# A GNN layer with a routed FFN on one core: projections of three blocks in three passes, one-hot placing of three blocks in two parts, and a new order of steps for the last blocks

### What does this kernel compute?

```python
def _L0_gnn_ref(nodes, edge_index, W, b_w, a, b_a):      # N = 625 nodes, D = 512, 20000 edges
    h = nodes @ W + b_w
    s_dst, s_src = h @ a[:512], h @ a[512:]
    e = leaky_relu(s_dst[dst] + s_src[src] + b_a, 0.2)
    w = jnp.exp(e)
    alpha = w / segment_sum(w, dst, N)[dst]
    return segment_sum(alpha[:, None] * h[src], dst, N)

def _L0_ffn_ref(x, Wr, br, W1, b1, W2, b2):              # E = 8 experts, H = F = 512
    probs = softmax(xt @ Wr + br); G = max(probs); idx = argmax(probs)
    h1 = relu(einsum('nh,ehf->nef', xt, W1) + b1)
    eo = einsum('nef,efh->neh', h1, W2) + b2
    return G * eo[idx]

x = x + _L0_gnn_ref(layernorm(x), edge_index, ...)
x = x + _L0_ffn_ref(layernorm(x), ...)
```

### What does the change do?

Blocks 2 to 4 are projected in float32r: x is the high part `xnT_hi` and the low part `xnT_lo`, W is `wg_hi` and `wg_lo`, and three products of four are summed. ScalarE writes the high parts, VectorE the low ones. ScalarE also takes the means of blocks 2 to 4 and the sums of squares, which VectorE's `block_stats` gave before. The high and low parts of W lie partly in weight slot 3, so expert 3's weights are loaded later. In placing, both experts share one matmul of 256 columns; blocks 1, 2 and 4 go in two float32r passes (high and low part of the row, times the one-hot), blocks 0 and 3 in float32. The low part is made on GpSimd for blocks 1 and 2 and on VectorE for block 4. The sum of squares of block 3's second normalisation moves to ScalarE. `choose(3)` now stands behind `add_gnn(4)`; the slot comes ahead of the gate. The copy of the placed rows is split between ScalarE and VectorE, and in the expert loop VectorE's `split_w2` and `add_b2` stand in another order. `test_windows` stands one batch later, its flag is read three batches later.

```diff
-BEFORE_ORDER = 5
 EVICT_AT = {3: (0, 1), 8: (2,), 9: (3,), 10: (4,), 11: (5,), 12: (6,)}
-SMALL_AFTER = 7
-STATS_AT = {1: 2, 2: 3, 4: 4}
+SMALL_AFTER = 10
+FULL = 2
+LOW_X = (4, 7, 8)
+LOW_W = 5
...
+IN_PARTS = (1, 2, 4)
+SQUARED = 3
 WBUF = 4
...
+        xnT_hi = over("xnT", KB * FULL * BP, "xnT_hi", [128, KB, N - FULL * BP])
+        xnT_lo = over("wt_fill", ROW + 3, "xnT_lo", [128, KB, N - FULL * BP])
+        slot3 = (WBUF - 1) * KB * D
+        wg_hi = [over("w2_sb", slot3, "wg_hi0", [128, KB, HW0]), over("w1_sb", slot3, "wg_hi1", [128, KB, HALF])]
+        wg_lo = [ctx.enter_context(nc.sbuf_tensor("wg_lo0", [128, KB, HW0], F32R)),
+                 over("w1_sb", slot3 + KB * HALF, "wg_lo1", [128, KB, HALF])]
...
-            for e in range(WBUF):
+            for e in range(WBUF - 1):
                 load_weights(0, e)
             sp.wait_ge(wt_done, NG)
             sp.dma_start(b2_bc, b2.partition_broadcast(128)).then_inc(b2_loaded, 16)
+            load_weights(0, WBUF - 1)
...
                         in_=xs[:, e, 0:D], in_offset=None, bounds_check=token_bound,
                         oob_is_err=False).then_inc(out_written, 16)
+            def low_row(b):
+                pool.wait_ge(xn_hi_ready, IN_PARTS.index(b) + 1)
+                nc.gpsimd.tensor_tensor(xn_lo[:, b, :], xn[:, b, :], xn_hi[:, b, :].bitcast(F32),
+                                        ALU.subtract).then_inc(xn_lo_ready, 1)
             pool.wait_ge(fill_stored, 16)
             inv_std2(0)
-            for b in range(NB):
-                if b + 1 < NB:
-                    inv_std2(b + 1)
-                scatter_rows(0, b)
+            inv_std2(1)
+            scatter_rows(0, 0)
+            low_row(1)
+            inv_std2(2)
+            scatter_rows(0, 1)
+            low_row(2)
+            inv_std2(3)
+            scatter_rows(0, 2)
+            inv_std2(4)
+            scatter_rows(0, 3)
+            scatter_rows(0, 4)
             scatter_out(0)
...
+            def mean_of(b):
+                if b == NB - 1:
+                    act.wait_ge(x_loaded[b], 32)
+                else:
+                    act.wait_ge(x_loaded[b], 16)
+                nc.scalar.activation(xn[:, b, :], rows[:, b, 0:D], ACT.Copy, scale=1.0 / D,
+                                     accum_out=mean_a[:, b:b + 1]).then_inc(mean_a_ready, 1)
             def centre(b):
...
+            def squares_of(b):
+                act.wait_ge(xn_ready, b + 1)
+                nc.scalar.activation(hx[:, b, H0:HXW], xn[:, b, :], ACT.Square,
+                                     accum_out=square_sum[:, b:b + 1]).then_inc(squares_ready, 1)
...
-                                     turn_bank[b % 2][:, 0:KB * BP].rearrange("p (k n) -> p k n", k=KB), ACT.Copy,
+                to = xnT[:, :, b * BP:(b + 1) * BP] if b < FULL else xnT_hi[:, :, (b - FULL) * BP:(b - FULL + 1) * BP]
+                nc.scalar.activation(to, turn_bank[b % 2][:, 0:KB * BP].rearrange("p (k n) -> p k n", k=KB), ACT.Copy,
                                      scale=-1.0).then_inc(xnT_ready, 1)
+            def high_w():
+                act.wait_ge(wg_loaded[0], 16)
+                act.wait_ge(wg_loaded[1], 16)
+                nc.scalar.copy(wg_hi[0][:, :, H0:HW0], wg[:, :, H0:HW0]).then_inc(wg_hi_made, 1)
+                nc.scalar.copy(wg_hi[1][:, :, :], wg[:, :, HW0:HXW]).then_inc(wg_hi_made, 1)
+            def high_wx():
+                act.wait_ge(wx_copied, 1)
+                act.wait_ge(wr_centred, 1)
+                nc.scalar.copy(wg_hi[0][:, :, 0:H0], wg[:, :, 0:H0]).then_inc(wx_hi_made, 1)
...
             copy_w_turn(1)
+            mean_of(2)
             centre(2)
             copy_w_turn(2)
             copy_w_turn(3)
             copy_xnT(2)
+            high_w()
+            fill_bias()
+            mean_of(3)
             centre(3)
-            fill_bias()
             copy_wx()
             copy_xnT(3)
             act.wait_ge(wx_done, 1)
             nc.scalar.copy(wg[:, :, SD:SD + NCAT], wx_ps.rearrange("p (k c) -> p k c", k=KB)).then_inc(wx_copied, 1)
             act.wait_ge(b1_turned, 1)
             nc.scalar.copy(b1T[:, :], b1_ps).then_inc(b1_copied, 1)
+            high_wx()
+            mean_of(4)
             centre(4)
+            squares_of(2)
+            squares_of(3)
+            copy_xnT(4)
             act.wait_ge(key_d_made, 1)
             for i, (at, q) in enumerate(SAME_WINDOW):
...
             high_w2(1)
+            def squares_of_row(b):
+                act.wait_ge(mean2_ready, 1)
+                nc.scalar.activation(xn[:, b, :], rows[:, b, 0:D], ACT.Square, bias=rows[:, b, MEAN:MEAN + 1], scale=-1.0,
+                                     accum_out=rows[:, b, VAR:VAR + 1]).then_inc(squares2_ready, 1)
+            def high_row(b):
+                act.wait_ge(xn2_ready, b + 1)
+                nc.scalar.copy(xn_hi[:, b, :], xn[:, b, :]).then_inc(xn_hi_ready, 1)
             def normalise_row(b):
                 act.wait_ge(shift_ready, b + 1)
...
                                      accum_out=gsum[:, b:b + 1]).then_inc(gates_exp, 1)
             for b in range(NB):
+                if b == SQUARED:
+                    squares_of_row(b)
                 normalise_row(b)
+                if b in IN_PARTS:
+                    high_row(b)
                 gate(b)
...
-                    act.wait_ge(near_placed[i], 1)
-                    nc.scalar.copy(xsT[:, i, :, :],
-                                   near_bank[i][:, :].rearrange("p (k n) -> p k n", k=KB)).then_inc(xsT_ready, 1)
+                def copy_near(e):
+                    act.wait_ge(near_placed[0], 1)
+                    nc.scalar.copy(xsT[:, e, 0:2, :], near_bank[0][:, :].rearrange("p (k s n) -> p s k n", k=2, s=2)[:, e, :, :]
+                                   ).then_inc(low_near_copied, 1)
                 if static:
-                    copy_near(0)
-                    copy_near(1)
+                    for e in range(NEAR):
+                        copy_near(e)
+                    act.sem_inc(xsT_ready, NEAR)
                 else:
...
             dve.wait_ge(src_paired, 1)
+            def low_w():
+                dve.wait_ge(wg_hi_made, 2)
+                nc.vector.tensor_tensor(wg_lo[0][:, :, H0:HW0], wg[:, :, H0:HW0], wg_hi[0][:, :, H0:HW0].bitcast(F32),
+                                        ALU.subtract).then_inc(wg_lo_made, 1)
+                nc.vector.tensor_tensor(wg_lo[1][:, :, :], wg[:, :, HW0:HXW], wg_hi[1][:, :, :].bitcast(F32),
+                                        ALU.subtract).then_inc(wg_lo_made, 1)
+            def low_wx():
+                dve.wait_ge(wx_hi_made, 1)
+                nc.vector.tensor_tensor(wg_lo[0][:, :, 0:H0], wg[:, :, 0:H0], wg_hi[0][:, :, 0:H0].bitcast(F32),
+                                        ALU.subtract).then_inc(wx_lo_made, 1)
+            def low_xnT(b):
+                dve.wait_ge(xnT_ready, b + 1)
+                at = slice((b - FULL) * BP, (b - FULL + 1) * BP)
+                nc.vector.scalar_tensor_tensor(xnT_lo[:, :, at], turn_bank[b % 2][:, 0:KB * BP].rearrange("p (k n) -> p k n", k=KB),
+                                               -1.0, xnT_hi[:, :, at].bitcast(F32), ALU.mult, ALU.subtract).then_inc(xnT_lo_made, 1)
...
                 if q == 1:
                     build_columns()
-                if q in STATS_AT:
-                    block_stats(STATS_AT[q])
+                if q == LOW_X[0]:
+                    low_xnT(2)
+                if q == LOW_W:
+                    low_w()
+                if q == LOW_X[1]:
+                    low_xnT(3)
+                    low_wx()
+                if q == LOW_X[2]:
+                    low_xnT(4)
...
                     halves = rows[:, b, 0:D].rearrange("p (t n) -> p t n", t=2)
-                    nc.vector.scalar_tensor_tensor(halves, pair[0:BP, :, AGG0:AGG0 + HALF], rden, halves, ALU.mult,
-                                                   ALU.add).then_inc(x2_ready, 1)
-                    dve.wait_ge(x2_ready, b + 1)
-                    link(nc.vector.bn_stats(stats[:, 0, :], rows[:, b, 0:D]))
-                    link(nc.vector.bn_aggr(rows[:, b, MEAN:MEAN + 2], stats[:, 0, :]))
+                    if b == SQUARED:
+                        nc.vector.scalar_tensor_tensor(halves, pair[0:BP, :, AGG0:AGG0 + HALF], rden, halves, ALU.mult,
+                                                       ALU.add, accum_out=sum_x2[:, :]).then_inc(x2_ready, 1)
+                        dve.wait_ge(x2_ready, b + 1)
+                        nc.vector.tensor_scalar(rows[:, b, MEAN:MEAN + 1], sum_x2[:, :], 1.0 / D, None,
+                                                ALU.mult).then_inc(mean2_ready, 1)
+                    else:
+                        nc.vector.scalar_tensor_tensor(halves, pair[0:BP, :, AGG0:AGG0 + HALF], rden, halves, ALU.mult,
+                                                       ALU.add).then_inc(x2_ready, 1)
```

(179 more changed lines are left out.)

30 lines of the change are left out of this document (14 added, 16 removed).

### What does the profiler show before the change?

The page is one execution under the profiler, slowest core; times in us unless marked ns, Lnnn a source line. Parts: engine busy times, 40 slices in busy tenths (PEclk is TensorE's granted clock), DMA queues, the critical chain, the costliest instruction groups (busy, mean ns, idle before and its releaser), DMA issues.

```text
span 142.3 us, 2623 instructions
## 1 busy us (share of the span) xinstructions
PE 132.8 (93%) x957; PEld 116.2 (82%) x957; DVE 109.4 (77%) x255; ACT 54.9 (39%) x113; POOL 39.6 (28%) x62
## 2 busy tenths in 40 slices
PE   7899999999999999999899899999999999999920
PEld 7789468889889888788699899898989898989700
DVE  0999998999997037999897058999999988958420
ACT  2846557221687000333303233182737373644000
POOL 7323345000033002146244300006053262612130
PEclk9999999999999999999999999999999999999997
DMA  4999999999940008702211329759898999010001
GB/s 113 302 329 346 275 277 394 387 385 386 387 178 5 0 0 286 309 12 61 78 39 51 94 59 296 280 178 396 241 397 282 401 288 360 15 69 28 5 35 54
DMA packets 15543, 28.73 MB, mean 202 GB/s; under 512 B 2526, under 2 KB 3754, under 8 KB 15398
## 3 DMA queue, kind: packets, MB, share of 16 engines
q1 hardware_dynamic: 13118, 25.83, 53.3%
q0 software_dynamic: 1760, 2.58, 5.8%
q10 hardware_dynamic: 648, 0.10, 0.5%
HBM read 23.81 MB, written 5.51 MB: 206 GB/s over the span
## 4 chain that ended last, share of the span: by engine, by line
PE 71%; DVE 17%; DMA 4%; issue 4%; POOL 1%; SPq 1%; DVEq 0%; POOLq 0%
PE pair L1347 20%; PE pair L1127 9%; PE pair L1175 7%; PE pair L1308 6%; PE pair L1368 5%; PE pair L1370 5%; PE pair L1369 5%; DMA wg<-in_L_gnn_W_dram 4%; PE pair L1204 3%; PE pair L1097 2%; DVE wexp_xsT L778 2%; DVE rows L852 2%; DVE stats L855 2%; PE pair L1334 2%; DVE ring_xs L758 2%
## 5 line engine op out<-in xcount | busy, mean ns | idle before, releaser
L1347 PEld LDWEIGHTS pair<-wexp_xsT,w_sb 128*128 128x128 f32 x256 | 29.6, 192 | 1.1 <-issue 0.6
L1347 PE MATMUL pair<-wexp_xsT,w_sb 128*128 128x128 f32 x256 | 29.8, 275 | 0.5 <-DVE flags L932 0.5
L490 POOL DMA_INDIRECT out_dram<-ring_xs x8 | 15.4, 1919 | 43.6 <-DVE ring_xs L979 43.6
L1204 PE MATMUL pair<-hx,wt_fill 125*125 125x265 f32 (+1 forms) x100 | 23.1, 387 | 0.0
L758 DVE TENSOR_TENSOR ring_xs<-iota_b,key_d 125x1260 bf16<-125x1260 bf16 (+3 forms) x32 | 22.4, 751 | 0.0
L1204 PEld LDWEIGHTS pair<-hx,wt_fill 125*125 125x125 f32 x100 | 18.4, 188 | 2.9
L916 DVE TENSOR_TENSOR w_lo<-w_sb,w_hi 128x2048 fp32r<-128x2048 f32 x8 | 18.3, 2289 | 2.3 <-ACT w_hi L622 2.3
L622 ACT CAST w_hi<-w_sb 128x2048 fp32r<-128x2048 f32 x8 | 15.1, 1897 | 12.1 <-PE pair L1370 12.1
L1127 PE MATMUL pair<-wg,xnT 128*125 128x256 f32 (+1 forms) x80 | 19.5, 392 | 0.2 <-DMA wg<-in_L_gnn_W_dram 0.2
L1127 PEld LDWEIGHTS pair<-wg,xnT 128*125 128x125 f32 x80 | 14.5, 188 | 2.8 <-ACT xnT L539 0.4
L630 ACT ACTIVATE xn<-rows,shift 125x512 f32<-125x512 f32 x5 | 4.1, 813 | 25.4 <-POOL shift L471 25.4
(11 more groups left out here) (145 smaller groups left out, 187.7 us busy)
## 6 DMA issues: line engine op xcount, KB each, us to landing
w_sb<-in_L_ffn_W_dram SPq DMA_DIRECT2D x16, 1024.0 KB, 11.8
xs_dram<-wt_fill SPq DMA_DIRECT2D x1, 2068.0 KB, 14.0
ring_xs<-xs_dram SPq DMA_DIRECT2D x8, 258.5 KB, 4.7
ring_xs<-in_L_ffn_b_dram SPq DMA_DIRECT2D x1, 2048.0 KB, 8.5
rows<-in_x_dram SPq DMA_DIRECT2D x4, 256.0 KB, 5.4
wg<-in_L_gnn_W_dram SPq DMA_DIRECT2D x2, 512.0 KB, 5.7
wt_fill<-in_L_gnn_b_w_dram SPq DMA_DIRECT2D x1, 256.0 KB, 7.0
rows<-in_x_dram SPq DMA_DIRECT2D x1, 224.0 KB
```

What stands on the lines that cost most here:

```text
L490: pool.indirect_dma_start(out=out, out_offset=bass.IndirectOffsetOnAxis(ap=xs[:, e, TOK:TOK + 1].bitcast(U32), axis=0), in_=xs[:, e, 0:D], ...
L1204: return nc.tensor.matmul(to, wt[:, k, b * BP:(b + 1) * BP], hx[:, k, at], start=(k == 0), stop=(k == NB - 1))
L1347: last = nc.tensor.matmul(to, w1_sb[:, e % WBUF, k, f * 128:(f + 1) * 128], xsT[:, e % 2, k, :], start=(k == 0), stop=(k == KB - 1))
```

### How fast was the old version?

| | |
|---|---|
| median of 3 runs | 145.78 us |
| profiled execution | 144.03 us, span 142.3 us |
| granted TensorE clock | 0.994 of full speed |
| PE, DVE, ACT, POOL busy | 132.8, 109.4, 54.9, 39.6 us |
| DVE busy in 10 to 20, 20 to 30, 30 to 40 us | 9.50, 9.57, 9.68 us |
| ACT busy in the same stretches | 5.89, 4.53, 4.19 us |
| one block's statistics on DVE, with the small steps behind (11.70 to 12.70 us) | 1.0 us |
| SPq load of the expert slots begins | 84.0 us |

### Did it help?

Run time went up by 2.2%.

The changed kernel takes 147.61 us (median of 4 runs, 147.27 to 148.77); the kernel before 145.78 us beside it (144.61 to 146.14). The ratio is 1.022 with a 95% interval of 1.015 to 1.028: slower, where faster was forecast.

A forecast was written before the change was run, and what follows sets the result against it. The prediction took the kernel as TensorE bound over nearly its whole span, with VectorE level in the first 41 us. It summed 145.78 + 1.0 (front stage) - 2.4 (placing) = 144.4 us, range 143.2 to 145.9.

The forecast's parts named there:

- TensorE and VectorE run level in the first 41 us: Front stage: TensorE is not the only bound, since VectorE too is idle for only a few tenths in all.
- +1.0 was charged: Front stage up to the counts: VectorE's net added work was estimated to lengthen it by 1.0 us.
- The additions: VectorE in the projections: low part of W 2.29 us, three low parts of x about 0.75 each, a small one.
- the three statistics of 1.0 us: VectorE in the projections: it loses three statistics of 1.0 us each.
- its old waits: VectorE in the front stage: two waits, into which 0.75 us of its +1.8 us net added work falls.
- that work does not end the stage: Projections: TensorE's saving does not end the stage, because the counts wait for VectorE's last eviction at 41.4 us.
- The saving itself: Projections: about 3 us less TensorE work in the six changed half blocks, at 1.3 to 1.4 us each.
- a stall of VectorE behind ScalarE's new work: Slower case: VectorE waits for the last xnT copy; front costs 3 us, tail gives back 2; 146.8 us; slower 0.13.
- 2.4 was forecast: Placing: done at 79.3 and layer 1 at about 79.5 instead of 81.93, 2.4 us less.
- VectorE's chain was to end last there: Placing: VectorE's chain for the last block ends last, starting about 1.7 us earlier, with the low part at 78.2.
- the expert slots still arrive in time: Behind the placing: experts stay TensorE bound and slots loaded from 84 us arrive in time; no loss charged.
- the sum of the prediction: Whole kernel: 145.78 + 1.0 - 2.4 = 144.4 us; chance of faster 0.76.

### Why was the prediction wrong?

The main cause: TensorE, made faster in the projections, had to wait for VectorE's last eviction behind them and stood idle for 1.40 us. Its granted clock then fell from 2.4 to 1.2 GHz (1.00 to 0.50) from 44 to 54 us, and the edge counts and the first aggregation took 4.84 us more. With the gap filled by 14 products of zeros, and nothing else changed, the clock stayed at 1.00, both stretches took what they take in the kernel before, and the kernel needed 142.69 us instead of 147.61, in separate comparisons. On one chip it needed 142.65 us with 5 such products, against 149.3 to 150.6 us in three executions of four without them, and 142.70 in the fourth, whose mean clock was as high as with them.

The two profiled executions, with spans of 142.3 and 145.9 us, differ by 3.6 us: 0.36 for the later eviction, 4.84 for the low clock, -2.99 for the placing, 1.09 for a wait for the expert slots and 0.3 behind it. The medians differ by 1.8 us only. The kernel before took 144.03 us in its profiled execution and 144.61 to 146.14 in the four of the comparison; no run tells why.

1. **That TensorE and VectorE run level in the first 41 us, and that this stage ends with VectorE's last eviction, was right.** VectorE's waits between its start at 3.4 us and that eviction were 0.97 us in all, though, more than the few tenths that the prediction names. The eviction came 0.36 us later, where +1.0 was charged. The additions were 4.2 us (low part of W 2.28, low parts of x 0.59, 0.59 and 0.59, W's small columns 0.15) instead of 4.8, the three statistics of 1.0 us went as foreseen, and its old waits (0.43, 0.32 and one of 0.22 that was not counted) took up most of the rest. So the charge for VectorE's work was a term of the right kind and 0.6 us too large.

2. **The step that failed is what was made of the TensorE work saved: "that work does not end the stage", and so it was set to zero.** It did not end the stage, but it cost 4.84 us. The saving itself was smaller than forecast: a half block of 256 columns fell from 1.73 to 1.45 us and one of 276 from 1.92 to between 1.60 and 1.73, some 1.7 us in six, not 3. The prediction's own numbers give 2.5 rather than 3: a half block at 1.79 us, less twelve passes of 0.115 us (half of the 0.23 us of 512 columns), saves 0.41 us. TensorE idled for less than 0.1 us ahead of that eviction in the kernel before, so what it saved turned into a gap, and the clock followed. The granted clock stood in the profile of the kernel before, 0.994 over the span, and was taken for a constant: the prediction has no term and no rival for it. With the projection half of the change alone the kernel took 149.34 us, against 144.39 for the kernel before beside it. In the kernel before, with half of the products of the last three half blocks left out and none of the change, a gap of 2.65 us came up and the time was 149.42 us: 2.6 us less work, 5.0 us more time.

3. **The way in which the time could end slower was named wrongly.** It was to be a stall of VectorE behind ScalarE's new work, 3 us in front and 146.8 us in all; that this lies nearer to 147.61 us than the forecast does is luck. VectorE had no such stall: its only wait between its start at 3.4 us and the last eviction is 0.34 us at 7.97 us, and ScalarE's copy of the last block's turned rows ended at 24.8 us, a microsecond before VectorE asked for it.

4. **The placing was right in kind, and what hangs behind it was missed.** From the end of the aggregation to layer 1 the kernel before needs 11.22 us, the kernel after 8.23: 3.0 us less, where 2.4 was forecast. VectorE's chain was to end last there; that holds up to the one-hot of block 3, for which TensorE waits 0.26 us until 80.80, and from there on TensorE works without a break until layer 1 at 84.16. What failed behind it is "the expert slots still arrive in time". `choose(3)` behind `add_gnn(4)` moves the slots of block 3, so that GpSimd's last scatters start at 81.88 and 83.45 us, the last one 0.7 us ahead of layer 1; before it was 3.5 us ahead of it (78.44 against 81.93). The loads of the slots, which wait for all scatters, begin at 90.49, 6.3 us after layer 1 (before: 83.99, 2.1 us after it). VectorE waits for them until 93.27, and TensorE is idle for 0.68 us and turns expert 2's rows 9.71 us after layer 1 began instead of 8.62. So 1.1 us of the 3.0 went back, and 0.3 us more behind it, whose cause was not sought. With the placing half alone the kernel took 143.19 us against 144.39.

5. **Without the low clock the sum of the prediction comes out, in part by luck.** It gave -1.4 us. Its terms were +1.0 in front (measured 0.36), -2.4 in the placing (-2.99) and nothing behind it (1.4): the first two errors nearly make up for the third. The kernel with the gap filled stands 1.7 us under the kernel before on its chip (ratio 0.986, 0.980 to 0.992), with the gap filled in part 2.0 us (0.988, 0.984 to 0.993), and one of four executions of the unchanged kernel after on that last chip, at a mean clock of 0.986, took 142.70 us.

The Trainium skill, "TensorE: Matmul & The Clock Gate", Part 1, says that the array's clock is gated to 1.2 GHz by default and that activity releases it to 2.4 GHz, and that the phase of this varies from run to run. These traces agree in the two levels; 142.70 and 150.56 us from one program fit with a phase that varies, but no run shows the phase. Of the rest they show something else: the granted clock reads 1.00 from the first two microseconds on, in which TensorE is busy for less than half of the time, and in the kernel after TensorE worked without a break from 41.83 us on and yet got 0.50 until 54.2. The Trainium skill, on the same page in the section "Why this matters for your kernels", warns of gaps between bursts of matmuls that are longer than the ones measured here. In the kernel after, 1.40 us were enough in seven of eight executions, and the measurement decides.

What stays open: no run here tells why 1.40 us lower the clock and 0.90 us don't, nor whether it is the gap alone or the gap together with what TensorE does around it; the filling products bring activity of their own. Nor is it shown in times what the three-pass projections are worth without the low clock: 142.69 us with the gap filled and 143.19 for the placing alone lie too near to each other to tell. The traces speak against a gain. With the gap filled the 98 counts start at 41.76 us, in the kernel before at 41.48: the work that TensorE saves ahead of them brings nothing, since they wait for VectorE.

### What carries over to other kernels?

Before making TensorE faster in a stage, look at what ends the stage: if it is another engine, the saving becomes idle time, and idle time of TensorE can cost more than the work saved, if the clock falls for the work behind the gap (here 4.84 us for 1.40 us of idling). Read the granted clock by stretches, not only its mean; where it falls behind a gap, a few products in the gap that change no result (0.7 us of them did it here) can give the time back. Where one program's executions fall into two groups of times, compare their clocks. A reordering that brings the critical chain forward can hold back what hangs from it on another queue, here the last scatter ahead of the slot loads.

### What did the runs show of the hardware?

- An idle time of TensorE was followed by a granted clock of 0.50 that began only after the engine had resumed, and lasted although TensorE was busy without a break. "Falls after" is counted from the end of the idle time:

| profiled kernel | idle us | falls after | at 0.50 for | counts and first aggregation longer by |
|---|---|---|---|---|
| after | 1.40 | 2.1 | 10.2 | 4.84 |
| projections alone | 1.40 | 2.1 | 10.2 | 4.84 |
| after, other chip (150.56 us) | 1.40 | 0.9 | 13.6 | 6.45 |
| before, half of three half blocks' products left out | 2.65 | 1.1 | 10.2 | 4.79 |

- 0.90 us of idle time at the same place left the mean clock at 0.984 to 0.988 in four executions of four, and at 1.00 behind the gap in the one with a trace. 1.00 us of idle time ahead of the first projections, in the last kernel of the table, left it at 1.00 too.
- In the kernel after, TensorE did 12 or 13 of the narrow bf16 counts in a microsecond at 0.50, against 20 to 22 at 1.00, and 4 records of the float32 aggregation (265 columns) against 6 or 7.
- From start to start a float32r pass of 256 columns took 0.12 us and one of 276 columns 0.13 us. Twelve of them for a half block of 256 columns took 1.45 us, the float32 form 1.73 us: a sixth less.
